# Loading the small inputs first on SyncE's queue, and a rewritten order of calls, in an attention and state-trace kernel

## The chip, the cores and the metric

The kernel runs on the 8 cores of one Trainium2 chip. Each core works on 4 of the 32 sequences and shares nothing with the others. The time is the device time in microseconds of the slowest core. Three runs of the kernel before gave 118.68, 120.72 and 123.74 us, a median of 120.72 us.

## The reference

For every sequence (256 positions, 256 channels), two steps with a residual each:

```python
bias = braak_embed[braak_stages]                 # one of 6 rows per sequence
q = x + bias
x = x + softmax(q @ key.T) @ key                 # key is also the value
# second step, on the new x
ctx   = causal_ema(x, tau_ctx)
gated = x * sigmoid([x, ctx] @ Wg.T + bg)
h1    = gelu(x @ Wn1.T + bn1)
mod   = 0.5 + sigmoid(h1 @ Wn2.T + bn2)          # 32 modulations
traces   = causal_ema(gated * mod[d], tau_raws[d])   # for each d of 32
temporal = sum_d traces[d] * softmax(blend)[d]
out = (gelu(x @ Ws.T + bs) * sigmoid(temporal @ Wt.T + bt)) @ Wo.T
x = x + layernorm(out) * gamma + beta
```

Here `causal_ema` is `h = alpha * h + input`, with `alpha` from the raw time constant. Products that need more than the fast format gives are made from a high part (the value rounded to fp32r) and a low part (what is left), in three matmuls.

## The kernel before

A core takes its 4 sequences in two pairs. `P` is 128 partitions, `NB` = 2 sequences in a pair, `S` = `D` = 256, `CT` = 2 blocks of 128 channels. All five engines have their instruction list written out by hand: each block (`sync`, `gpsimd`, `scalar`, `tensor`, `vector`) first defines small functions and then calls them in a fixed order. `first`, `second`, `last` and `final` are the functions for four overlapping stages, and a number behind them is a sequence, a channel block or a unit. An engine never overtakes: what stands behind a wait waits too. Engines meet in semaphores only.

The program runs so:

- **Start.** VectorE turns the stage numbers `stI` into the one-hot `hot` (L1474, L1476). TensorE multiplies it with the 6 embedding rows `emb` (L964 for the first pair, L971 for the second). VectorE subtracts `xT` from the first result to get the (negated) queries (L1489). `spin` (L978) is a matmul on zeros that keeps TensorE active.
- **First pair's attention.** `scores` (L1070), minimum by row (`least`, L1630), exponentials (`exps`), transposes, a split into `probTh` and `probTl` (L1643), `attend` (L999 to L1001), `residual` (L1655), and transposes of the new x. `blend_weights` (L1510) makes the tile that the transposes for `wrep` need.
- **First pair's gates.** The running context (`context`, L1718), the hidden layer, modulations and gates (L1170 to L1213). It ends in `ms` (L1685) and the gated values `gT` (L1735).
- **Near units.** Within chunks of 16 steps, the traces are a table `near` (16 powers of the decay rates times the blend weights) times `ms`: `near_unit` and `near_rows` on TensorE (L1039, L1053), a product with `gT` on VectorE (L1552, L1572), sums on GpSimd (`add`, L451, `add_rows`, L461) and two on VectorE. What goes from chunk to chunk runs through `states` and `far_rows`. Under the near units of the first pair lies the second pair's attention, under those of the second pair the first pair's output. The last 12.5 us are the second pair's output.

The table `near` is in high and low parts too. ScalarE makes the 16 high parts (`near_high`, L635). VectorE makes low parts 0 to 7 (`near_low`, L1523): 0 to 4 read the blend row from PSUM (`nearP`), 5 to 7 from SBUF (`wrep`). GpSimd makes 8 to 15, in two steps (L378 and L387).

SyncE's queue carries the large loads (L284 to L312). ScalarE's queue issues four small ones before ScalarE does anything else (`load_small`, L580 to L583): the columns, `blend`, the stage numbers (broadcast to 128 partitions) and the 6 embedding rows. In DRAM, `x_chn` and `f_chn` have the channel block outside of the sequence, so that one sequence's `xT` is two runs of 1 KB on each partition.

## Time and profile before

| | us |
|---|---|
| three runs | 118.68, 120.72, 123.74 |
| the profiled execution | 119.61 |
| its span on the slowest core, 6 | 117.8 |
| spans of the eight cores | 114.3 to 117.8 |

| engine, core 6 | busy us | share |
|---|---|---|
| TensorE matmul (PE) | 96.3 | 82% |
| VectorE (DVE) | 84.9 | 72% |
| GpSimd (POOL) | 72.0 | 61% |
| ScalarE (ACT) | 57.1 | 48% |

The span runs from the first to the last instruction of a core; the time has 1.8 us around it. The page cuts the span in 40 slices of 2.94 us and gives the busy tenths of each engine:

```profile
PE   6205999299999482989969999999999799999910
DVE  0004607939699999589999998997648998278471
DMA  1699999860000000000000000000000000001213
```

TensorE does next to nothing in slices 1 and 2, while the DMA engines are filling up, is full from slice 4 on with few exceptions, and thins out in the last two. The averages of the table hide this: each stage has a bound of its own.

### The profile page before, as it was taken

The page shows a single profiled execution, that of the slowest core. Times are in us where ns is not written, and L with a number is a line of the kernel's source. Part 1 is how long each engine was busy: PE and PEld are TensorE (multiplying, and loading weights), DVE is VectorE, ACT ScalarE, POOL GpSimd, SP SyncE. Part 2 cuts the span into 40 slices and gives each one's busy share as a digit, 9 for nine tenths or more (in the row PEclk, how much of TensorE's full clock was granted, in tenths as well). Part 3 has the DMA queues.
Part 4 walks back from the last instruction along what each step waited for, and adds up shares of the span by engine and source line. Part 5 has one row for each costly group of instructions (what it writes and reads, how often), then busy time and mean ns, then how long its engine had stood idle before and what let it go on. Part 6 is the DMA issues. An engine that isn't in the chain of part 4 may idle for free.

```text
span 117.8 us, 1789 instructions; the slowest of 8 cores (114.3 to 117.8 us)
## 1 busy us (share of the span) xinstructions
PE 96.3 (82%) x553; PEld 80.6 (68%) x553; DVE 84.9 (72%) x162; ACT 57.1 (48%) x146; POOL 72.0 (61%) x85
## 2 busy tenths in 40 slices
PE   6205999299999482989969999999999799999910
PEld 2004576179799472968848799989989599997800
DVE  0004607939699999589999998997648998278471
ACT  0500295099995995667649696800230620203520
POOL 5000009737996292259999888678888688762050
PEclk9999999999999998599999999999999999999995
DMA  1699999860000000000000000000000000001213
GB/s 3 97 251 291 312 313 344 223 187 20 6 3 0 3 0 0 0 0 0 6 0 0 0 3 0 6 0 0 0 0 0 8 3 0 0 0 71 107 51 127
DMA packets 3989, 7.17 MB, mean 61 GB/s; under 512 B 774, under 2 KB 1932, under 8 KB 3980
## 3 DMA queue, kind: packets, MB, share of 16 engines
q1 hardware_dynamic: 3536, 7.01, 20.5%
q10 hardware_dynamic: 444, 0.05, 0.3%
q8 instruction: 4, 0.07, 0.2%
q14 instruction: 5, 0.04, 0.1%
HBM read 6.01 MB, written 1.05 MB: 60 GB/s over the span
## 4 chain that ended last, share of the span: by engine, by line
PE 59%; DVE 21%; DMA 7%; issue 7%; ACT 2%; ACTq 1%; POOLq 1%; DVEq 0%; POOL 0%
DMA stI<-in_stage 7%; PE nearP L1053 6%; PE recP L1148 5%; PE attP L1070 4%; PE nearP L1039 4%; DVE prod L1510 3%; PE tailP L1122 3%; PE attP L1122 3%; PE tailP L1112 3%; PE tailP L978 2%; PE tailP L1286 2%; PE recP L1245 2%; PE attP L999 2%; DVE recP L1718 2%; PE recP L1010 2%
## 5 line engine op out<-in xcount | busy, mean ns | idle before, releaser
L461 POOL TENSOR_TENSOR acc<-acc,prod 128x416 f32<-128x416 f32 (+12 forms) x26 | 17.0, 655 | 5.5 <-POOL acc L461 3.2
L1572 DVE TENSOR_TENSOR prod<-nearP,gT 128x480 f32<-128x480 f32 (+14 forms) x30 | 11.8, 417 | 6.7 <-PE nearP L1053 5.6
L451 POOL TENSOR_TENSOR acc<-acc,prod 128x832 f32<-128x832 f32 (+12 forms) x13 | 14.8, 1141 | 1.7 <-POOL acc L451 1.5
L1053 PE MATMUL nearP<-ms,near 128*128 128x128 f32 (+4 forms) x64 | 12.0, 302 | 0.8 <-DVE prod L1572 0.8
L1039 PE MATMUL nearP<-ms,near 128*128 128x256 f32 (+4 forms) x32 | 9.7, 376 | 3.1 <-DVE ms L1685 2.6
L1552 DVE TENSOR_TENSOR prod<-nearP,gT 128x448 f32<-128x448 f32 (+11 forms) x22 | 10.5, 509 | 2.1 <-PE nearP L1039 2.1
L430 POOL TENSOR_TENSOR knl<-kn,knh 128x512 fp32r<-128x512 f32 x2 | 2.5, 1264 | 15.6 <-ACT knh L676 15.6
L1053 PEld LDWEIGHTS nearP<-ms,near 128*128 128x128 f32 x64 | 9.4, 190 | 2.3 <-DVE prod L1572 1.5
L1039 PEld LDWEIGHTS nearP<-ms,near 128*128 128x128 f32 x32 | 5.3, 196 | 5.0 <-DVE ms L1685 2.8
L1148 PE MATMUL recP<-gn,lv 128*128 128x256 f32 x32 | 8.3, 386 | 0.5 <-ACT gn L704 0.5
L387 POOL TENSOR_TENSOR near<-Hw,near 128x512 fp32r<-128x512 f32 x4 | 6.0, 1498 | 3.5 <-ACT near L635 3.5
L964 PE MATMUL nearP<-gn,hot 6*128 6x256 f32 x4 | 2.1, 669 | 6.4 <-DVE hot L1476 6.4
L635 ACT ACTIVATE near<-wrep,evenless 128x256 fp32r<-128x256 f32 x16 | 7.3, 504 | 0.0
L978 PE MATMUL tailP<-still 128*128 128x512 bf16 x17 | 6.4, 496 | 1.0 <-DVE still L1467 1.0
L704 ACT COPY gn<-recP 128x512 f32<-128x512 f32 x4 | 2.4, 594 | 9.2 <-PE recP L1010 9.2
L484 POOL TENSOR_TENSOR lv<-mN,leave 128x512 f32<-128x512 f32 x4 | 6.1, 1514 | 0.7 <-ACT mN L843 0.7
L1148 PEld LDWEIGHTS recP<-gn,lv 128*128 128x128 f32 x32 | 5.6, 190 | 1.2 <-issue 0.7
L964 PEld LDWEIGHTS nearP<-gn,hot 6*128 6x128 f32 x4 | 1.2, 318 | 7.5 <-DVE hot L1476 7.3
L1630 DVE TENSOR_REDUCE negmax<-attP 128x2 f32<-128x512 f32 x4 | 2.8, 688 | 4.4 <-PE attP L1070 4.4
L378 POOL TENSOR_TENSOR Hw<-wrep,y 128x512 f32<-128x512 f32 x4 | 4.1, 1042 | 2.7 <-ACT wrep L598 2.7
L1070 PE MATMUL attP<-kT,xT 128*128 128x256 f32 x16 | 5.8, 542 | 0.0
L697 ACT ACTIVATE prob<-attP,negmax 128x256 f32<-128x256 f32 x8 | 3.7, 469 | 4.1 <-DVE negmax L1630 4.0
(218 smaller groups left out, 312.9 us busy)
## 6 DMA issues: line engine op xcount, KB each, us to landing
out<-y SPq DMA_DIRECT2D x4, 256.0 KB, 2.1
prod<-in_weights SPq DMA_DIRECT2D x1, 640.0 KB, 12.7
xT<-in_x_chn SPq DMA_DIRECT2D x2, 256.0 KB, 7.3
kT<-in_f_chn SPq DMA_DIRECT2D x2, 256.0 KB, 8.4
kn<-in_f_pos SPq DMA_DIRECT2D x2, 256.0 KB, 9.1
gT<-in_x_chn SPq DMA_DIRECT2D x1, 512.0 KB, 9.7
xn<-in_x_pos SPq DMA_DIRECT2D x2, 256.0 KB, 12.6
y<-in_f_chn SPq DMA_DIRECT2D x1, 512.0 KB, 13.1
```

What stands on the lines that cost most here:

```text
L451: pool.tensor_tensor(d, d, src, ALU.add).then_inc(near_pool, 1)
L461: pool.tensor_tensor(d, d, src, ALU.add).then_inc(near_pool, 1)
L484: pool.tensor_tensor(lv[:, at], mN[:, at].unsqueeze(2).to_broadcast(each), leave[:, :, :].unsqueeze(1).to_broadcast(each), ALU.mult).then_ ...
L635: act.activation(near[:, j, :], wrep[:, :], ACT.Copy, scale=evenless[:, j:j + 1]).then_inc(c_nearhi, 1)
L978: pe.matmul(bank, still[:, :], still[:, :].unsqueeze(1).to_broadcast([P, N // P, P]), start=True, stop=True)
L1039: ins = pe.matmul(p[:, at:at + CHN * k], near[:, j, t * P:(t + 1) * P], ms[:, pr, :].rearrange("p (c k) -> p c k", k=CH)[:, :, 0:k], start ...
L1053: ins = pe.matmul(p[:, t * n:(t + 1) * n], near[:, j, t * P:(t + 1) * P], ms[:, pr, of(b)].rearrange("p (c k) -> p c k", k=CH)[:, :, 0:k], ...
L1070: ins = pe.matmul(attP[:, b, t * S:(t + 1) * S], q[:, k, b, t * P:(t + 1) * P], f[:, k, b, :], start=(k == 0), stop=(k == CT - 1))
L1122: ins = pe.matmul(tail[:, b, t * D:(t + 1) * D], soma[:, pa, k, at], WoF[:, k, :], start=(k == 0), stop=(k == CT - 1))
L1148: ins = pe.matmul(recP[:, i % 2, (m % 2) * D:(m % 2 + 1) * D], lv[:, b * ST + m * REP // CS, at:at + REP, :].rearrange("p c n -> p (c n)") ...
L1552: dve.tensor_tensor(dst, src, gv, ALU.mult).then_inc(near_dv, 1)
L1572: dve.tensor_tensor(dst, src, gv, ALU.mult).then_inc(near_dv, 1)
```

## The change

**Loads.** ScalarE issues none. `columns` now holds what `blend` and `wn2` held (202 numbers for each partition), and is the first transfer on SyncE's queue. The embedding and the stage numbers follow the first `xT`, and the stage numbers go to 6 partitions, not 128. `x_chn` and `f_chn` have the sequence outermost, so a sequence is one run of 2 KB for each partition. The first weights come before the second pair's x, the soma weights behind it.

**Low parts.** `IN_PSUM` is 12: VectorE makes low parts 0 to 11 from PSUM, GpSimd 12 to 15.

**Orders.** ScalarE, TensorE, VectorE and GpSimd have new call orders. `first_gates` has a wait of its own on the low parts of x2.

```diff
@@ tables and tiles @@
-        Wn2, Wn2h, Wn2l = sb("Wn2", [P, REP * NT]), sb("Wn2h", [P, REP * NT], F32R), sb("Wn2l", [P, REP * NT], F32R)
+        blT = cols[:, 3 * CT + 4:3 * CT + 4 + CT * NT].rearrange("p (t n) -> p t n", n=NT)
+        Wn2 = cols[:, 3 * CT + 4 + CT * NT:]
+        Wn2h, Wn2l = sb("Wn2h", [P, REP * NT], F32R), sb("Wn2l", [P, REP * NT], F32R)
-        stI = sb("stI", [P, B], I32)
+        stI = sb("stI", [NSTAGE, B], I32)
-        xT = sb("xT", [P, CT, NB, S])
+        xT = sb("xT", [P, NB, CT, S])
-        PLAIN = CH // 2
-        IN_PSUM = PLAIN - 3
+        IN_PSUM = CH // 2 + 2 * CT
@@ sync @@
-                sp.dma_start(xT[:, :, b, :], x_chn[0][:, :, b]).then_inc(xT_in[b], 16)
+                sp.dma_start(xT[:, b], x_chn[0][:, b]).then_inc(xT_in[b], 16)
+                sp.dma_start(stI[:, :], stage.partition_broadcast(NSTAGE)).then_inc(stage_in, 16)
+                sp.dma_start(emb[0:NSTAGE, :], embed).then_inc(embed_in, 16)
+                sp.dma_start(cols[:, :], columns).then_inc(cols_in, 16)
@@ gpsimd @@
             keys_low(0)
+            gate_weights()
+            mods_weights()
             keys_low(1)
             queries()
-            near_powers(8)
-            near_powers(10)
             hidden_weights_low()
-            near_powers(12)
-            gate_weights()
-            near_powers(14)
             gate_weights_low(0)
             gate_weights_low(1)
+            near_powers(12)
+            near_powers(14)
@@ scalar @@
-                act.dma_start(cols[:, :], columns).then_inc(cols_in, 16)
-                act.dma_start(blT[:, :, :], blend).then_inc(blend_in, 16)
-                act.dma_start(stI[:, :], stage.partition_broadcast(P)).then_inc(stage_in, 16)
-                act.dma_start(emb[0:NSTAGE, :], embed).then_inc(embed_in, 16)
@@ scalar, order: second.exps and second.prob_high @@
-            second.exps(0)
             first.context_high(0)
...
-            second.prob_high(0)
-            near_high(5)
-            soma_weights_high()
...
             first.gate_tanh(1)
             first.first_keep_mods(0)
+            second.exps(0)
+            second.exps(1)
+            near_high(12)
+            second.prob_high(0)
@@ tensor @@
-                        if j < PLAIN:
+                        if j < IN_PSUM:
                             pe.wait_ge(c_near, j + 1)
...
                     if b == 0:
                         pe.wait_ge(w_low[0], 1)
                         pe.wait_ge(c_bias, 1)
+                    pe.wait_ge(x2l_dv, b + 1)
@@ tensor, order: second pair's attention @@
-            second.scores(1)
-            second.turn_prob(0)
             first.first_gates(0)
             first.first_gates(1)
...
             first.first_gates_context(1)
+            second.scores(1)
             second.near_unit(0)
             second.near_unit(1)
-            second.attend(0)
@@ vector @@
-                dve.scalar_tensor_tensor(out=near[:, j, :], in0=nearP[1][:, 0:D] if j < IN_PSUM else wrep[:, :],
+                dve.scalar_tensor_tensor(out=near[:, j, :], in0=nearP[1][:, 0:D],
```

Three places of the new lists, as the compiled programs have them (line, operation, out<-in, shape). First SyncE's queue from its first transfer, before:

```order
L284 DMA xT<-in_x_chn 128x2x256
L288 DMA kT<-in_f_chn 128x2x256
L284 DMA xT<-in_x_chn 128x2x256
L288 DMA kT<-in_f_chn 128x2x256
L292 DMA kn<-in_f_pos 128x512 x2
L308 DMA Wn<-in_wn 128x128
L300 DMA gT<-in_x_chn 128x1024
L304 DMA prod<-in_weights 128x1280
```

and now (`prod<-in_weights` is the first set of weights, `gT` the second pair's x):

```order
L314 DMA cols<-in_columns 128x202
L282 DMA xT<-in_x_chn 128x512
L310 DMA gn<-in_embed 6x256
L306 DMA stI<-in_stage 6x4
L282 DMA xT<-in_x_chn 128x512
L286 DMA kT<-in_f_chn 128x512 x2
L290 DMA kn<-in_f_pos 128x512 x2
L302 DMA prod<-in_weights 128x1280
L298 DMA gT<-in_x_chn 128x1024
```

Two transfers, 101 KB and 256 KB, now stand ahead of the embedding and the stage numbers in their queue.

Second, VectorE from the first queries on to the second row minimum. Before (L1510 is `blend_weights`, L1630 is `least`):

```order
L1502 TENSOR_REDUCE blM<-prod 128x2
L1503 TENSOR_SCALAR blM<-blM 128x2
L1489 TENSOR_TENSOR xT<-nearP0,xT 128x2x256
L1630 TENSOR_REDUCE negmax<-attP 128x2
L1508 RECIPROCAL blR<-blS 128x2
L1510 TENSOR_SCALAR prod<-prod,blR 128x128 x2
```

and now:

```order
L1486 TENSOR_TENSOR xT<-nearP0,xT 128x512 x2
L1499 TENSOR_REDUCE blM<-cols 128x2
L1500 TENSOR_SCALAR blM<-blM 128x2
L1505 RECIPROCAL blR<-blS 128x2
L1507 TENSOR_SCALAR prod<-cols,blR 128x128 x2
L1627 TENSOR_REDUCE negmax<-attP 128x2 x2
```

The blend weights stand ahead of both row minima, where they stood between them.

Third, VectorE from the first pair's context on to its gates (L1718 the running context, L1463 `halved_columns`, L1523 `near_low`, L1685 `ms`, L1735 `gT`). Before:

```order
L1718 SCALAR_TENSOR_TENSOR recP<-alphas,recP 128x256 x2
L1523 SCALAR_TENSOR_TENSOR near<-nearP1,y,near 128x256
L1463 TENSOR_SCALAR cols<-cols 128x5
L1718 SCALAR_TENSOR_TENSOR recP<-alphas,recP 128x256 x2
L1725 TENSOR_TENSOR ctxl<-recP,ctxh 128x2x256 x2
L1692 TENSOR_TENSOR hs<-nearP0,hs 64x512
L1630 TENSOR_REDUCE negmax<-attP 128x2
L1523 SCALAR_TENSOR_TENSOR near<-nearP1,y,near 128x256
L1643 TENSOR_TENSOR probTl<-attP,probTh 128x2x256
L1523 SCALAR_TENSOR_TENSOR near<-wrep,y,near 128x256 x3
L1685 SCALAR_TENSOR_TENSOR ms<-recP,ms 64x256
```

and now:

```order
L1715 SCALAR_TENSOR_TENSOR recP<-alphas,recP 128x256 x4
L1722 TENSOR_TENSOR ctxl<-recP,ctxh 128x2x256
L1520 SCALAR_TENSOR_TENSOR near<-nearP1,y,near 128x256
L1627 TENSOR_REDUCE negmax<-attP 128x2
L1520 SCALAR_TENSOR_TENSOR near<-nearP1,y,near 128x256
L1689 TENSOR_TENSOR hs<-nearP0,hs 64x512
L1722 TENSOR_TENSOR ctxl<-recP,ctxh 128x2x256
L1520 SCALAR_TENSOR_TENSOR near<-nearP1,y,near 128x256 x5
L1682 SCALAR_TENSOR_TENSOR ms<-recP,ms 64x256
L1520 SCALAR_TENSOR_TENSOR near<-nearP1,y,near 128x256 x2
L1682 SCALAR_TENSOR_TENSOR ms<-recP,ms 64x256
```

`halved_columns` has gone to the head of VectorE's list, the split of the second pair's probabilities and one row minimum have gone behind the gates, and four low parts have come in; all read PSUM.

## Rows read from the trace of the kernel before

**Rows 1.** Cores: span from the first to the last instruction, mean granted TensorE clock

```profile
core 4: 116.9 us, clock 0.928
...
core 6: 117.8 us, clock 0.972
```

**Rows 2.** Chain of waits that ended last: start us, us, what

```profile
1.61 8.02 DMA stI<-in_stage
...
10.15 2.07 PE nearP L964 x4
```

**Rows 3.** Timeline, core 6: start us, us, engine line op [idle before it <-releaser]

```profile
9.86 0.23 DVE L1476 TENSOR_SCALAR hot<-stF,rowF 128x4 f32<-128x4 f32 x1
...
15.06 2.14 ACT L618 COPY prod<-y 32x128 f32<-32x128 f32 x8
```

**Rows 4.** Timeline, core 4, the same instruction

```profile
8.96 0.23 DVE L1476 TENSOR_SCALAR hot<-stF,rowF 128x4 f32<-128x4 f32 x1
```

**Rows 5.** DMA issues on the page: tile, queue, count, KB each, median us to landing

```profile
prod<-in_weights SPq DMA_DIRECT2D x1, 640.0 KB, 12.7
xT<-in_x_chn SPq DMA_DIRECT2D x2, 256.0 KB, 7.3
...
cols<-in_columns ACTq DMA_DIRECT2D x1, 5.0 KB, 1.7
```

**Rows 6.** Window, core 6: us, engines busy (instructions), PEclk, DMA share, GB/s

```profile
4.00:7.00 3.00, 0.00 (x0) 0.00 (x0) 0.00 (x0) 0.42 (x2) 0.00 (x0) 1.00 0.84 162
```

**Rows 7.** Timeline, core 6, scores of the first pair

```profile
17.67 2.79 PE L1070 MATMUL attP<-kT,xT 128*128 128x256 f32 x9
...
17.93 2.49 POOL L430 TENSOR_TENSOR knl<-kn,knh 128x512 fp32r<-128x512 f32 x2 [15.61 <-ACT knh L676]
...
19.14 3.66 DVE L1510 TENSOR_SCALAR prod<-prod,blR 128x128 f32<-128x128 f32 x2
...
20.38 2.33 POOL L424 TENSOR_TENSOR gT<-bias,gT 128x1024 f32<-128x1024 f32 x1
22.72 0.68 DVE L1630 TENSOR_REDUCE negmax<-attP 128x2 f32<-128x512 f32 x1
```

**Rows 8.** Timeline of ScalarE, core 6, the first attended rows split

```profile
29.60 0.59 ACT L728 CAST x2h<-recP 128x512 fp32r<-128x512 f32 x1
30.08 0.51 ACT L635 ACTIVATE near<-wrep,evenless 128x256 fp32r<-128x256 f32 x1
```

**Rows 9.** Timeline, core 6, up to the first near unit

```profile
34.46 2.37 POOL L435 TENSOR_TENSOR knl<-soma,knh 128x1024 fp32r<-128x1024 f32 x1
34.57 2.29 DVE L1463 TENSOR_SCALAR cols<-cols 128x5 f32<-128x5 f32 x1
...
41.85 2.58 POOL L468 TENSOR_TENSOR x2b<-x2n,gamma_beta 128x1024 f32<-128x1024 f32 x1
...
46.27 1.19 PE L1039 MATMUL nearP<-ms,near 128*128 128x512 f32 x2 [2.63 <-DVE ms L1685]
```

**Rows 10.** L1523 by form: duration ns min/median/max, first and last start us

```profile
L1523 DVE SCALAR_TENSOR_TENSOR near<-nearP,y,near x5: 460/473/483, 26.8 to 40.7; 128x256 fp32r<-128x256 f32 x5
L1523 DVE SCALAR_TENSOR_TENSOR near<-wrep,y,near x3: 472/476/2604, 41.7 to 44.6; 128x256 fp32r<-128x256 f32 x3
```

**Rows 11.** Groups of VectorE by form: shapes, count | busy us, mean ns | idle before

```profile
L1630 DVE TENSOR_REDUCE negmax<-attP 128x2 f32<-128x512 f32 x4 | 2.8, 688 | 4.4 <-PE attP L1070 4.4
...
L1552 DVE TENSOR_TENSOR prod<-nearP,gT 128x480 f32<-128x480 f32 x2 | 1.3, 652 | 1.7 <-PE nearP L1039 1.7
```

**Rows 12.** Windows of core 6 by stage, columns as in the other windows

```profile
32.00:46.27 14.27, 10.16 (x78) 9.46 (x76) 13.60 (x20) 11.30 (x24) 9.07 (x7) 1.00 0.01 2
46.27:74.50 28.23, 26.85 (x157) 22.77 (x157) 25.95 (x50) 20.42 (x49) 23.11 (x17) 0.94 0.00 1
74.50:105.30 30.80, 30.01 (x198) 27.45 (x198) 23.64 (x46) 7.23 (x23) 24.53 (x34) 1.00 0.01 2
```

**Rows 13.** A window of core 6 in which the granted clock is low

```profile
46.50:49.50 3.00, 3.00 (x13) 2.82 (x14) 2.24 (x4) 2.56 (x6) 1.28 (x1) 0.50 0.00 0
```

More of the change, by code:

```diff
@@ L15, with build @@
 P = 128
-ORDER = ("x_pos", "f_pos", "x_chn", "f_chn", "stage", "embed", "blend", "columns", "rows", "wn2", "weights")
-def build(nc, x_pos, f_pos, x_chn, f_chn, stage, embed, blend, columns, rows, wn2, weights, out):
+ORDER = ("x_pos", "f_pos", "x_chn", "f_chn", "stage", "embed", "columns", "rows", "weights")
+def build(nc, x_pos, f_pos, x_chn, f_chn, stage, embed, columns, rows, weights, out):
     PAIRS, _, NB, ST, D = x_pos.shape
-    _, _, CT, _, S = x_chn.shape
+    _, _, _, CT, S = x_chn.shape
     B = PAIRS * NB
-    NT = blend.shape[2]
+    NT = (columns.shape[1] - 3 * CT - 4 - P) // CT
     NSTAGE = embed.shape[0]
```

320 lines of the change are left out of this document (160 added, 160 removed).

## The prediction

> **What bounds the kernel now.** I read the cores first: core 6 is the slowest, at 117.8 us [rows 1]. Its granted clock is no worse than on core 4, so what sets it apart must be looked for elsewhere. The page puts PE at 82% busy, but the 40 slices show where it is not: the first seven and the last two. So I cut the run into stages and asked of each which wait ends last.
>
> *Start, 0 to 9.9 us.* The chain of waits begins with the stage numbers: issued at 1.61 us, landed 8.02 us later [rows 2]. Only then does VectorE make `hot`, at 9.86 us [rows 3]. On core 4 this is at 8.96 us [rows 4]. The bias products (2.07 us for the first pair's) follow, then the scores. Nothing computes in the meantime, so the start is latency of loads.
>
> *Scores of the first pair, up to 22.7 us.* TensorE has both score tiles at 17.67 + 2.79 = 20.46 us, but the second row minimum starts at 22.72 us [rows 7]. In between VectorE is in two small instructions, L1510, for 3.66 us. The first ends where GpSimd's split of the keys ends (17.93 + 2.49 = 20.42), the second where GpSimd's queries end (20.38 + 2.33 = 22.71). They read SBUF while GpSimd does, and wait for it.
>
> *Gates of the first pair, 32.0 to 46.3 us.* VectorE is busy 13.60 of 14.27 us, more than any other engine [rows 12], so it is the bound. Two of its pieces are waits in disguise: `halved_columns`, 5 numbers for each partition, takes 2.29 us and ends with GpSimd's key split (34.46 + 2.37 = 36.83); and one `near_low` out of `wrep` takes 2604 ns where those out of PSUM take 460 to 483 [rows 9, 10], under GpSimd's L468 (41.85 + 2.58 = 44.43). TensorE idles 2.63 us and starts the first near unit at 46.27 us [rows 9].
>
> *Near units.* From 46.27 to 74.50 us PE is busy 26.85 and DVE 25.95 of 28.23 us: both nearly full. From 74.50 to 105.30 us PE is busy 30.01 of 30.80 us and alone is the bound [rows 12]. The last 12.5 us are a chain without alternatives.
>
> **The change, part by part**, against the profiled execution's own 119.61 us.
>
> *1. Small loads.* The stage numbers become 6 small pieces in place of 128, but stand behind 101 + 256 KB in SyncE's queue and are its fourth issue, near 2.7 us (0.73 us for the first, some 0.65 us for each). No row shows such a load. Bound from below: with nothing of its queue in its way it would need only the 1.7 us of today's columns [rows 5], and land at 4.4 us. Bound from above: it takes what one `xT` takes, 7.3 us [rows 5], so 10.0 us, a loss of 0.3 us against 9.66. In between: the engines moved 162 GB/s from 4 to 7 us [rows 6], so 366 KB (101 + 256 KB, in thousands of bytes) are through at 4 + 2.26 = 6.3 us. Landing comes later than the data: the first `xT` could be through by 5.6 us at this rate, and with 7.3 us from its issue to landing it is at 8.0 us; but that is a median of two, the first is the quicker, and small pieces of the other queue ran between. I add half of this lag, 1.1 us, and take 7.4 us: 2.3 us gained on core 6. On core 4, whose `hot` is 0.9 us earlier, it is 1.4 us; its span is 0.9 us shorter too, so both cores end alike. The columns, now 101 KB, land later than today's 5 KB, but nothing on the path asks for them before `hot` does. VectorE's `still`, and so TensorE's first spins, wait behind the columns, in time in which TensorE idles anyway. **2.3 us, from -0.3 to 5.3.**
>
> *2. Blend weights ahead of the row minima.* They now run before GpSimd has keys to split, and the second minimum starts when its scores are there: 22.72 - 20.46 = **2.2 us**. The blend exponentials now stand behind 17 small copies on ScalarE, where 8 of them take 2.14 us [rows 3]: some 4.5 us from the powers on, which are there 1.5 us after `hot`. With a microsecond for the exponentials that is 7 us after `hot`, and the first minimum comes 8.5 us after it (18.34 against 9.86 us). No loss from there, with 1.5 us to spare.
>
> *3. VectorE before the gates.* Out of its 14.27 us go: `halved_columns`, 2.29; the hold on the low part, 2.60 - 0.47 = 2.13; one minimum and the split of the second pair's probabilities, each over 512 numbers for each partition out of PSUM, 2 x 0.69 [rows 11]; a reciprocal of a few numbers, some 0.2. That is 6.0 us. In come four low parts from PSUM, 4 x 0.473 = 1.9 us [rows 10]. Net 4.1 us. Against it stands ScalarE: `x2_high` starts at 29.60 us, right behind a full list [rows 8], and now has two more high parts (0.51 us each at most) and the soma weights ahead of it, less the 0.3 us of `Wn2h`. It slips by some 1.1 us, and the second `x2_high`, which today is held by a high part that moves away, by 0.6 us. **3.4 us**, from 1.5 (ScalarE becomes the bound all the way) to 4.1.
>
> *4. Near units of the first pair.* VectorE takes over the minimum, the split and the reciprocal: 1.5 us more. Today it idles 1.7 us for a near unit [rows 11] that stood behind `attend`, at a granted clock of 0.50 in this stretch, which is 1.2 GHz, after TensorE's idle time [rows 13], and 0.4 us elsewhere. With scores in the gap that idle time is nearly gone, and `attend` comes later. GpSimd has two tables of 1.5 us less to make. 2.1 - 1.5 = 0.6; I take **0.5 us**, from -4 (rival B) to 1.8.
>
> *5. Everything else.* Second pair's near units: the same matmuls, full PE: 0. New orders there can shorten the 0.79 us in which PE idles, no more. The weights come before other loads; the first ones (12.7 us to land [rows 5]) are now waited for by GpSimd ahead of the second key split. They may land as late as today, 19.6 us, before `attend` waits: from there GpSimd needs 3.2 us, and `attend` for the second sequence is due at 22.9 us. Cost 0. The extra wait in `first_gates` asks for what `first_hidden` has already waited for.
>
> Sum: 2.3 + 2.2 + 3.4 + 0.5 = 8.4 us. 119.61 - 8.4 = **111.2 us**. The median of the three runs, 120.72, is 1.1 us above the profiled one, and their spread is 5 us: 112.3 us would be as fair an outcome.
>
> **The rivals.**
>
> *A. The start gains nothing.* The stage numbers have left a queue of their own, where they had only small pieces about them, for a queue with 357 KB ahead. If these land as the first `xT` does now, the four issues of start-up give back all of part 1: 119.61 - 6.1 = 113.5 us. For: every transfer of SyncE's queue takes over 7 us to land. Against: today that queue shares the engines with 128 pieces of 16 bytes and 128 of 256 bytes, which go. The Trainium skill, DMA: Bandwidth & Descriptors, section Queues, rings and completion order, has each DMA engine take turns between the queues that have work and go through one queue in order; it would put the stage numbers behind all of the 357 KB, and take their turns from them; by it the sum would be this rival's 113.5 us. No row of this profile shows it, as both queues are at work from the start. The chance rests on the rows: 0.17.
>
> *B. The second pair's attention comes too late.* Its exponentials wait behind both gate tanhs and a table load, and `turn_prob`, `attend(0)` and `attend(1)` stand in TensorE's list ahead of near units. If each of the three stalls TensorE for one ScalarE and one VectorE step (0.59 + 0.69 us), VectorE soon lacks near units: 3.8 us back. 111.2 + 0.5 + 3.8 = 115.5 us. For: both engines are nearly full there, no slack to catch up. Against: there are 2 to 3 units between these steps, 0.65 us of VectorE each. Chance 0.16; with A as well, 0.02, 117.8 us.
>
> *C. More is gained.* The stage numbers land at 5 us, and PE's idle time in the second pair's units goes: 111.2 - 2.4 - 0.8 = 108.0 us. Chance 0.08.
>
> *D. Slower: the clock.* With fewer pauses the near units run denser, and the granted clock falls for long. At 0.50 a stretch does half the work, so every 2 us of it cost 1. The gain is gone after 17 us at 1.2 GHz, and the kernel is over 2% slower after 22 us. If all of PE's 26.85 us of work under the first pair's units ran so, and today only 3 us do, it would be 111.2 + 24 = 135 us. For: the clock does fall once on the slow core. Against: it fell after an idle stretch [rows 9, 13], and in 30.8 us of nearly full PE it is 1.00 [rows 12]. Chance 0.02.
>
> **How the numbers follow.** Forecast 0.55, A 0.17, B 0.16, A and B 0.02, C 0.08, D 0.02. The likeliest case gives 111.2 us. The range takes C's edge and B's: 108.0 to 115.7 us. A run of this kernel can tell about 2% from no change, 2.4 us: faster is under 118.3 us. All but D, the joint case in part, and what I have not thought of lie there: faster 0.92, within 2% 0.05, slower 0.03.
>
> **What would show it.** Right: `hot` at 7 to 8 us on every core; the two blend instructions under 0.4 us each and the second minimum at once behind its scores; `halved_columns` ahead of GpSimd's first key split; every `near_low` below 0.5 us; the first near unit at about 38 us (46.27 - 2.3 - 2.2 - 3.4 = 38.4) with the clock at 1.00; 27 to 28 us from there to the second pair's units; then 43 us as before. Wrong: `hot` at 9 us or later (A); PE idle ahead of `turn_prob` or `attend` (B), a first stage of near units over 29 us; a granted clock of 0.50 for over 5 us (D); a wait of GpSimd for the first weights that `attend` then waits for.

## The result and the profile after

The changed kernel takes 109.1 us (median of 4 runs, 108.9 to 109.4), the kernel before 118.7, 119.4, 120.7 and 123.7 us beside it. Some executions of any kernel take some per cent longer, most of them with a low clock on one die; ratios, intervals and the times of b_all, a_bcast and a_pool leave them out. The ratio of the changed kernel is 0.917, with a 95% interval of 0.910 to 0.923: about 10 us less. The forecast was 111.2 us with a range of 108.0 to 115.7. The time lies in the range, 2.1 us below the forecast. The changed kernel's profiled execution is at 108.94 us, 10.7 us below that of the kernel before (119.61).

First the page, and the cores; core 5 is now the slowest:

```profile
span 107.2 us, 1783 instructions; the slowest of 8 cores (105.6 to 107.2 us)
...
PE 94.1 (88%) x553; PEld 78.7 (73%) x553; DVE 76.6 (71%) x166; ACT 56.3 (53%) x146; POOL 65.2 (61%) x81
...
PEclk9999999999999999999999999999999999999999
```

```profile
core 5: 107.2 us, clock 0.999
core 6: 105.6 us, clock 0.999
```

Before, the cores' spans lay 3.5 us apart (114.3 to 117.8, [rows 1] has two of them), now 1.6 us. The granted clock has no low slice.

The chain of waits begins as in [rows 2], with the stage numbers (start, us, what), and the page's DMA issues (tile, queue, KB each, us to landing) answer [rows 5]:

```profile
2.14 4.02 DMA stI<-in_stage
```

```profile
xT<-in_x_chn SPq DMA_DIRECT2D x2, 256.0 KB, 3.7
...
cols<-in_columns SPq DMA_DIRECT2D x1, 101.0 KB, 2.0
```

From issue to landing it is 4.02 us instead of 8.02, and `hot` is at 6.38 us. `xT` needs 3.7 us in place of 7.3, although three loads and 107 KB have joined its queue. On the eight cores it is 3.1 to 4.4 us in place of 5.5 to 7.7. The data also starts to flow earlier than on core 6 before. Windows of that core, and then of core 5 now (columns as in [rows 6]):

```profile
1.00:4.00 3.00, 2.72 (x6) 0.71 (x6) 0.15 (x1) 1.06 (x1) 1.28 (x9) 1.00 0.30 4
```

```profile
1.00:4.00 3.00, 0.95 (x3) 0.28 (x3) 0.24 (x3) 1.40 (x3) 1.27 (x9) 1.00 0.61 138
4.00:7.00 3.00, 0.86 (x3) 0.35 (x2) 0.70 (x6) 0.00 (x0) 0.00 (x0) 1.00 0.77 160
```

Scores and row minima of the first pair (timeline, core 5), against [rows 7]:

```profile
11.18 5.45 PE L1066 MATMUL attP<-kT,xT 128*128 128x256 f32 x16
...
12.71 0.48 DVE L1507 TENSOR_SCALAR prod<-cols,blR 128x128 f32<-128x128 f32 x2
...
14.84 0.69 DVE L1627 TENSOR_REDUCE negmax<-attP 128x2 f32<-128x512 f32 x1 [1.65 <-PE attP L1066]
...
16.67 0.69 DVE L1627 TENSOR_REDUCE negmax<-attP 128x2 f32<-128x512 f32 x1 [1.14 <-PE attP L1066]
```

The two blend instructions take 0.48 us together in place of 3.66, and the second minimum follows its scores at once. Then the small instructions of [rows 9, 10], by line: ns min/median/max, first and last start.

```profile
L1460 DVE TENSOR_SCALAR cols<-cols x1: 172/172/172, 2.8 to 2.8; 128x5 f32<-128x5 f32 x1
```

```profile
L1520 DVE SCALAR_TENSOR_TENSOR near<-nearP,y,near x12: 471/477/485, 20.5 to 35.3; 128x256 fp32r<-128x256 f32 x12
```

`halved_columns` takes 172 ns in place of 2289, and all twelve low parts take 471 to 485 ns; there is no 2604 any more.

To compare stages I cut both runs at VectorE's own marks: second minimum, first product of the near units, first product of the second pair's near units, end. The windows of before (core 6), and of after (core 5), with columns as in [rows 12]:

```profile
22.72:47.46 24.74, 20.40 (x140) 17.76 (x141) 21.23 (x37) 20.57 (x45) 15.69 (x13) 0.98 0.12 31
47.46:75.10 27.64, 26.27 (x161) 22.37 (x159) 25.32 (x50) 19.85 (x50) 22.65 (x18) 0.96 0.00 1
75.10:117.80 42.70, 36.54 (x225) 32.40 (x223) 30.49 (x60) 9.93 (x32) 27.16 (x40) 0.96 0.07 26
```

```profile
16.67:37.49 20.82, 20.22 (x140) 16.93 (x139) 17.09 (x35) 19.84 (x42) 14.20 (x10) 1.00 0.35 113
37.49:64.40 26.91, 25.86 (x164) 21.54 (x162) 26.23 (x53) 17.94 (x43) 19.15 (x15) 1.00 0.00 1
64.40:107.20 42.80, 36.53 (x225) 32.52 (x223) 28.46 (x60) 10.26 (x34) 26.96 (x41) 1.00 0.07 25
```

With `hot` 3.5 us earlier (9.86, 6.38) and 2.6 us less from there to the second minimum (12.86, 10.29), the gates' stage 3.9 us shorter (24.74, 20.82), the near units 0.7 us shorter (27.64, 26.91) and the rest 0.1 us longer, the sum is 10.6 us, the difference of the two spans.

The same marks on all eight cores of one profiled execution of each kernel, medians over the cores in us (the last column is the number of cores whose granted clock fell between two microseconds before the near units and the second pair's):

| kernel | `hot` | to 2nd minimum | to near units | to second pair's | to the end | cores with a fall |
|---|---|---|---|---|---|---|
| before | 8.8 | 12.9 | 24.7 | 27.6 | 42.7 | 7 |
| b_loads | 5.5 | 10.7 | 24.8 | 27.6 | 42.7 | 5 |
| b_blend | 8.7 | 10.3 | 24.5 | 26.4 | 42.8 | 1 |
| b_hold | 8.9 | 10.6 | 21.3 | 27.2 | 42.7 | 0 |
| b_defer | 8.8 | 10.6 | 21.2 | 29.9 | 42.7 | 8 |
| b_all | 5.8 | 10.5 | 21.2 | 27.1 | 42.8 | 0 |
| b_first | 3.9 | 12.9 | 24.7 | 27.6 | 42.8 | 6 |
| after | 5.6 | 10.2 | 20.8 | 26.9 | 42.8 | 0 |
| a_actq | 5.5 | 11.1 | 20.8 | 26.9 | 42.8 | 0 |
| a_bcast | 6.0 | 10.0 | 20.8 | 26.9 | 42.8 | 0 |
| a_runs | 6.1 | 10.0 | 20.8 | 26.9 | 42.8 | 0 |
| a_first | 2.4 | 12.6 | 20.8 | 26.9 | 42.8 | 0 |
| a_pool | 5.6 | 9.9 | 20.8 | 26.9 | 43.1 | 0 |
| a_best | 2.4 | 11.9 | 20.8 | 26.9 | 43.0 | 0 |

(The second column has two values where the blend instructions stand between the minima: on some cores only one of the two waits, as on core 5 before, where both take 1.83 us. The number of such cores differs from execution to execution, so the median of this column differs between kernels that have the same order here.) b_all, a_actq, a_bcast and a_runs have no ratio, and ran at another time than the changed kernel, so a difference of some tenths of a microsecond in their times is not settled.

### The profile page after: what moved, and what is told of

Its sections match the earlier page's. It is cut to its first block, busy times and chain, and to the rows that moved or that the text cites. A ratio compares the mean times of both kernels' runs of the same rounds, so it can differ in the third digit from the quotient of the medians.

```text
span 107.2 us, 1783 instructions; the slowest of 8 cores (105.6 to 107.2 us)
## 1 busy us (share of the span) xinstructions
PE 94.1 (88%) x553; PEld 78.7 (73%) x553; DVE 76.6 (71%) x166; ACT 56.3 (53%) x146; POOL 65.2 (61%) x81
## 4 chain that ended last, share of the span: by engine, by line
PE 45%; DVE 19%; ACT 10%; POOL 9%; issue 8%; DMA 4%; POOLq 1%; SPq 1%; DVEq 1%; ACTq 0%
POOL acc L469 8%; PE attP L1066 5%; PE nearP L1049 4%; DMA stI<-in_stage 4%; PE tailP L1118 3%; PE attP L1108 3%; PE recP L1144 3%; PE nearP L1035 3%; PE tailP L1283 3%; DVE near L1520 3%; ACT near L632 2%; DVE prod L1549 2%; PE tailP L974 2%; PE nearP L960 2%; PE tailP L1108 2%
## 5 line engine op out<-in xcount | busy, mean ns | idle before, releaser
L1049 PE MATMUL nearP<-ms,near 128*128 128x128 f32 (+4 forms) x64 | 11.9, 303 | 0.0
L1549 DVE TENSOR_TENSOR prod<-nearP,gT 128x448 f32<-128x448 f32 (+11 forms) x22 | 10.6, 515 | 0.4 <-PE nearP L1035 0.2
L492 POOL TENSOR_TENSOR lv<-mN,leave 128x512 f32<-128x512 f32 x4 | 5.4, 1358 | 7.4 <-ACT mN L806 7.4
L1035 PE MATMUL nearP<-ms,near 128*128 128x256 f32 (+4 forms) x32 | 8.6, 356 | 0.2
L974 PE MATMUL tailP<-still 128*128 128x512 bf16 x17 | 5.9, 451 | 3.0 <-DVE still L1464 3.0
L753 ACT ACTIVATE prob<-attP 128x256 f32<-128x256 f32 x4 | 1.5, 380 | 11.7 <-PE attP L1118 11.7
L1663 DVE TENSOR_TENSOR Hw<-recP,wrep 128x512 f32<-128x512 f32 x8 | 5.2, 682 | 0.7 <-PE recP L1144 0.7
L1066 PEld LDWEIGHTS attP<-kT,xT 128*128 128x128 f32 x16 | 4.5, 282 | 1.2 <-issue 0.3
L745 ACT ACTIVATE tailP<-tailP,cols 128x256 f32<-128x256 f32 x4 | 1.6, 444 | 7.1 <-PE tailP L1108 7.1
L1520 DVE SCALAR_TENSOR_TENSOR near<-nearP,y,near 128x256 fp32r<-128x256 f32 x12 | 5.2, 477 | 0.1
```

The lines of the kernel that those rows point to most:

```text
L492: pool.tensor_tensor(lv[:, at], mN[:, at].unsqueeze(2).to_broadcast(each), leave[:, :, :].unsqueeze(1).to_broadcast(each), ALU.mult).then_ ...
L974: pe.matmul(bank, still[:, :], still[:, :].unsqueeze(1).to_broadcast([P, N // P, P]), start=True, stop=True)
L1035: ins = pe.matmul(p[:, at:at + CHN * k], near[:, j, t * P:(t + 1) * P], ms[:, pr, :].rearrange("p (c k) -> p c k", k=CH)[:, :, 0:k], start ...
L1049: ins = pe.matmul(p[:, t * n:(t + 1) * n], near[:, j, t * P:(t + 1) * P], ms[:, pr, of(b)].rearrange("p (c k) -> p c k", k=CH)[:, :, 0:k], ...
L1066: ins = pe.matmul(attP[:, b, t * S:(t + 1) * S], q[:, b, k, t * P:(t + 1) * P], f[:, b, k, :], start=(k == 0), stop=(k == CT - 1))
L1520: dve.scalar_tensor_tensor(out=near[:, j, :], in0=nearP[1][:, 0:D], scalar=powers[:, j:j + 1], in1=near[:, j, :].bitcast(F32), op0=ALU.mul ...
```

## The experiments

### Parts of the change on the kernel before

**b_loads**, all the new loads, no call order:

```diff
@@ ScalarE
-            load_small()
@@ SyncE
+            load_columns()
             load_xT(0)
-            load_kT(0)
+            load_embedding()
+            load_stages()
             load_xT(1)
+            load_kT(0)
```

> The kernel before with the new loads only: the columns packed with the blend and modulation weights, the small loads first on SyncE's queue, stage numbers for 6 partitions, sequence outermost, weights earlier. All call orders stay old. My theory (the start of all eight cores is the landing time of the loads, and everything else keeps its distance): hot goes from 9.86 to about 6.4 us, the second row minimum from 22.7 to about 19.3 us, and the time falls by 3.3 to 3.5 us, to about 116.5 us. Rival 1 (the gain at the start is eaten later by a wait that the old order has in it, such as the keys' split on GpSimd or the later columns): hot at 6.4 us, but under 1.5 us off the time. Rival 2 (the loads gain only together with the new orders): hot stays above 8 us.

Measured 116.4 us (ratio 0.975, 0.966 to 0.983), 3.3 us less. `hot` goes from 8.8 to 5.5 us, and the stages from the second minimum on keep their lengths. The stage up to it is 12.8 us on three cores, the two slowest among them, as it is on most cores before; on the other five the two blend instructions take only 1.6 to 2.2 us together. My theory held; the loads need no new order to pay.

**b_blend**:

```diff
-            first.least(0)
             blend_weights()
+            first.least(0)
             first.least(1)
```

> The kernel before with one call moved: VectorE makes the blend weights ahead of the first row minimum instead of between the two. My theory (the two small instructions wait for GpSimd's SBUF reads, and here GpSimd has none yet): each takes under 0.4 us, the second minimum starts at 20.5 us in place of 22.7, and the time falls by 2.2 us. Rival (the two minima are not what the chain waits for; ScalarE's exponentials or GpSimd's queries end later anyway): the minimum comes earlier and the time falls by under 1 us. Other rival (the blend exponentials on ScalarE are late, so VectorE stops ahead of the first minimum): the first minimum later than 18.3 us.

Measured 116.3 us (0.974, 0.965 to 0.983), 3.4 us less, of which the mechanism predicts 2.2. By line, and the stage of near units on two cores of the same execution (columns as in [rows 12]; core 0 first, then core 7):

```profile
L1510 DVE TENSOR_SCALAR prod<-prod,blR x2: 280/283/286, 15.6 to 15.8; 128x128 f32<-128x128 f32 x2
```

```profile
42.48:70.38 27.90, 26.64 (x157) 22.17 (x155) 26.32 (x49) 19.88 (x50) 21.83 (x18) 0.94 0.00 1
```

```profile
45.30:71.69 26.39, 25.21 (x157) 20.86 (x155) 25.59 (x50) 19.74 (x50) 22.65 (x18) 1.00 0.00 1
```

Both instructions are down from 1.36 and 2.38 us to 0.28, and the first minimum is no later. The rest is mostly the stage of near units. On core 0 the clock fell in it, on core 7 it did not, and the same work takes 27.90 against 26.39 us: 1.5 us. Half of this is not the clock itself. VectorE's first sum (L1580, of two inputs in SBUF) starts 4.29 us after the first product on core 0 and 3.52 us after it on core 7, and then takes longer as well, since it runs into another GpSimd instruction (core 0, then core 7):

```profile
46.77 2.18 DVE L1580 TENSOR_TENSOR acc<-acc,prod 128x960 f32<-128x960 f32 x1
```

```profile
48.82 1.41 DVE L1580 TENSOR_TENSOR acc<-acc,prod 128x960 f32<-128x960 f32 x1
```

That is 0.8 us each. Before, 7 of 8 cores had such a fall, here 1 of 8. So with this call the near units also lost some 1.2 us (27.6, 26.4). I had no term for that, and one profiled execution of each kernel doesn't show that the call is the cause.

**b_hold**, `halved_columns` early, and low parts 5 to 7 from PSUM:

```diff
-        IN_PSUM = PLAIN - 3
+        IN_PSUM = PLAIN
@@ VectorE's calls
             blend_max()
+            halved_columns()
@@
-            halved_columns()
```

> The kernel before with two edits: halved_columns is made behind blend_max, before GpSimd reads the keys, and low parts 5 to 7 are read from PSUM in place of SBUF. No work leaves VectorE. My theory (in the gates' stage VectorE is the bound and 2.29 + 2.13 us of its busy time are waits for GpSimd's SBUF reads): the first near unit starts some 4 us earlier, at 42.3 us, if ScalarE and TensorE keep up, at least 3 us earlier if they don't; time down by 3 to 4 us. Rival (another engine is as late as VectorE there, and the busy time was slack): every instruction gets short, but the first near unit moves by under 1.5 us, and so does the time.

Measured 115.7 us (0.968, 0.961 to 0.975), 4.0 us less. The forms of L1523, and the stage up to the first near product on core 7:

```profile
L1523 DVE SCALAR_TENSOR_TENSOR near<-nearP,y,near 128x256 fp32r<-128x256 f32 x8 | 3.5, 474 | 0.0
```

```profile
22.70:44.03 21.33, 20.48 (x145) 17.93 (x146) 16.90 (x35) 19.56 (x44) 14.63 (x13) 1.00 0.09 30
```

All eight low parts take 474 ns on average. Of 4.4 us of waits 3.4 us come out of the stage (24.7, 21.3): VectorE is busy only 16.9 us of it, TensorE (with its spins) 20.5 and ScalarE 19.6. VectorE is no longer the bound. The near units get 27.2 us without any fall of the clock, where b_blend has 26.4: a part of what the stage lost is given back there. It is the same kind of wait. VectorE's first sum and a GpSimd instruction now start within 0.1 us of each other, and whichever is first makes the other wait. On core 0 it is GpSimd, on core 1 VectorE:

```profile
43.58 1.28 POOL L387 TENSOR_TENSOR near<-Hw,near 128x512 fp32r<-128x512 f32 x1 [2.23 <-ACT near L635]
43.67 2.21 DVE L1580 TENSOR_TENSOR acc<-acc,prod 128x960 f32<-128x960 f32 x1
```

```profile
47.22 2.31 POOL L387 TENSOR_TENSOR near<-Hw,near 128x512 fp32r<-128x512 f32 x1 [2.23 <-ACT near L635]
47.22 1.16 DVE L1580 TENSOR_TENSOR acc<-acc,prod 128x960 f32<-128x960 f32 x1
```

The six cores whose sum takes 2.2 us or more need 27.1 to 27.2 us for the near units, the two with 1.16 us need 26.2.

**b_defer**, on top of b_hold:

```diff
@@ VectorE
-            second.least(1)
             near_low(4)
-            second.prob_low(0)
@@
             second.near_unit(1)
+            second.least(1)
+            second.prob_low(0)
@@ TensorE
-            second.attend(0)
             second.near_unit(2)
             second.near_unit(3)
+            second.attend(0)
```

> The kernel with the two holds taken out (as in the run before this one), and in addition the second minimum and the split of the second pair's probabilities moved behind near unit 1 on VectorE, with the attention product behind near unit 3 on TensorE. My theory (1.4 us leave the stage that VectorE bounds and come back in a stage where VectorE has 2 us of idle time): first near unit 1.0 to 1.4 us earlier than with the holds taken out alone, the time 0.5 to 1.4 us lower. Rival (the near units are as full as the gates' stage, so work that is moved there costs the same): no difference from the kernel without the holds. Other rival (the second pair's attention gets late and PE stops): slower than it by over 1 us.

Measured 118.6 us (0.991, 0.986 to 0.996): 2.9 us slower than b_hold. My theory fell, the second rival came true. On core 0, the stages and the longest waits (engine, line, for what: us, times, longest):

```profile
20.00:41.22 21.22, 20.33 (x141) 17.26 (x141) 15.79 (x33) 19.52 (x44) 16.89 (x13) 1.00 0.29 77
41.22:71.10 29.88, 27.23 (x158) 22.72 (x158) 26.90 (x51) 20.64 (x51) 21.83 (x18) 0.94 0.00 1
```

```profile
DVE x2n L1655 <- PE attP L1001: 2.4, 1, 2.4
...
DVE near L1523 <- ACT near L635: 1.0, 1, 1.0
```

VectorE has 1 us less to do before the near units and waits 1.0 us for ScalarE's high part instead: the stage is hardly shorter (21.2, 21.3). Behind it, `attend(0)` stands 2.4 us in VectorE's way, close to what rival B of the prediction has for three such places, and the clock falls on all cores. Work taken off VectorE gains nothing once it is not the bound; the changed kernel moves ScalarE's and TensorE's calls too.

**b_all**, the edits of b_loads, b_blend and b_hold in one kernel.

> The kernel before with the three edits together that brought it 3.3, 3.4 and 4.0 us each: the new loads, the blend weights ahead of the row minima, and no waits of VectorE for GpSimd's reads before the near units. No other call is moved: the minimum and split of the second pair's probabilities stay in the gates' stage, GpSimd still makes low parts 8 to 15, and the order of the second half is the old one. My theory now, with the run in which the deferral alone brought nothing (these three are the whole gain, and the other new orders net to nothing): 109.0 to 109.6 us, the first near unit within 1 us of the changed kernel's. Rival (the other orders carry at least 1.5 us, which the three do not reach, for instance as ScalarE becomes the bound of the gates' stage): 110.6 us or more.

Two of its four runs count, at 110.6 us each. That is some 9 us below the kernel before, and 1.5 us above the changed kernel. Between the slowest cores of both lie 0.4 us in the gates' stage, 0.2 in the near units (six of eight cores have the held sum of b_hold here, none of the changed kernel), 0.6 us up to `hot` (6.97, 6.38) and 0.4 us from there to the second minimum (10.74, 10.29). The rival's threshold is just met by the time. Stage by stage, though, all the other edits of order, the four more low parts and the deferral among them, are worth 0.6 us. The microsecond at the start comes from one slow core: the medians differ by 0.5 us there.

### What made the start slow

**b_first**, the kernel before, two lines moved:

```diff
             def load_small():
+                act.dma_start(stI[:, :], stage.partition_broadcast(P)).then_inc(stage_in, 16)
+                act.dma_start(emb[0:NSTAGE, :], embed).then_inc(embed_in, 16)
                 act.dma_start(cols[:, :], columns).then_inc(cols_in, 16)
                 act.dma_start(blT[:, :, :], blend).then_inc(blend_in, 16)
-                act.dma_start(stI[:, :], stage.partition_broadcast(P)).then_inc(stage_in, 16)
-                act.dma_start(emb[0:NSTAGE, :], embed).then_inc(embed_in, 16)
```

> The kernel before with the order of its four small loads on ScalarE's queue turned: stage numbers (still broadcast to 128 partitions) and embedding rows ahead of the columns and the blend row. Everything else is old. My theory, from the run with the small loads on ScalarE's queue again (a load of many pieces waits for the loads ahead of it in its own queue, and the 8.02 us were mostly the columns and the blend row ahead of it, 6.3 us to land): the stage numbers land 4 us or less after their issue, hot at 6.5 us or earlier, first queries then wait for xT; the time falls by 1 to 3 us. Rival (128 pieces of 16 bytes beside the 2 KB pieces of the other queue are slow wherever they stand): hot no more than 1 us earlier, about 119 us.

Measured 115.9 us in two runs (0.968, 0.958 to 0.979), 3.9 us less: as much as all the new loads, within the noise. Chain of waits, and the DMA issues:

```profile
1.14 5.00 DMA gn<-in_embed
```

```profile
stI<-in_stage ACTq DMA_DIRECT2D x1, 2.0 KB, 3.1
...
cols<-in_columns ACTq DMA_DIRECT2D x1, 5.0 KB, 5.9
```

The stage numbers, still 128 pieces, land in 3.1 us in place of 8.0 (on the eight cores 2.7 to 5.4 in place of 5.7 to 8.0), and it is the columns that now take 5.9 us instead of 1.7. So most of the 8.02 us of [rows 2] was the place behind two other loads of 128 pieces in a queue that shared the engines with SyncE's. The rival fell. TensorE now starts with the landing of the embedding rows (1.14 + 5.00 us).

**a_actq**, the changed kernel, its three small loads on ScalarE's queue:

```diff
@@ ScalarE, first
+            act.dma_start(cols[:, :], columns).then_inc(cols_in, 16)
+            act.dma_start(stI[:, :], stage.partition_broadcast(NSTAGE)).then_inc(stage_in, 16)
+            act.dma_start(emb[0:NSTAGE, :], embed).then_inc(embed_in, 16)
@@ SyncE
-            load_columns()
             load_xT(0)
-            load_embedding()
-            load_stages()
```

> The changed kernel with its three small loads (columns, stage numbers for 6 partitions, embedding rows) issued from ScalarE's queue again, ahead of ScalarE's work, and none of them on SyncE's. My theory (what counts is that 128 + 128 small pieces went; the queue itself counts little, since the first xT then goes first on its queue, and the engines are shared): hot within 1 us of the changed kernel's 5 to 6 us, time within 1 us of 109.1. Rival (the queue is the point: a load on a second queue has to wait for its turns behind the large pieces of the first, so it lands late as before): hot at 8 us or later and 111.5 us or more.

Measured 110.0 us (109.2 to 110.2, 4 runs), 0.9 us above the changed kernel, with `hot` as early. The DMA issue and, on core 0, the chain:

```profile
cols<-in_columns ACTq DMA_DIRECT2D x1, 101.0 KB, 5.5
```

```profile
0.72 3.81 DMA cols<-in_columns
```

What is late is the columns: 3.0 to 5.5 us on the eight cores against 1.9 to 3.2 us where they are first on SyncE's queue. VectorE halves them before anything else, and TensorE's first `spin` waits for that. My theory held and the rival fell: the queue is not the point for 6 pieces; for a load of 128 pieces it is.

**a_bcast**, stage numbers to 128 partitions again:

```diff
-        stI = sb("stI", [NSTAGE, B], I32)
+        stI = sb("stI", [P, B], I32)
-                sp.dma_start(stI[:, :], stage.partition_broadcast(NSTAGE)).then_inc(stage_in, 16)
+                sp.dma_start(stI[:, :], stage.partition_broadcast(P)).then_inc(stage_in, 16)
-                link(dve.tensor_copy(stF[:, :], stI[:, :]))
+                link(dve.tensor_copy(stF[:, :], stI[0:NSTAGE, :]))
```

> The changed kernel with the stage numbers broadcast to 128 partitions again (128 pieces of 16 bytes in place of 6), of which 6 are read. Same queue and place. My theory (small pieces each cost an engine a turn, 8 a DMA engine, so some tenths of a microsecond): hot 0.3 to 1 us later, time up by as much. Rival (the number of pieces is what made the old load take 8.02 us from issue to landing): hot 2 us or more later, 111 us or more. Other rival (it counts for nothing): hot and time unchanged within 0.3 us.

```profile
stI<-in_stage SPq DMA_DIRECT2D x1, 2.0 KB, 5.4
```

`hot` is 0.4 us later in the median of the cores and 1.4 us on the slowest (7.74 us). The one run that counts took 109.2 us, the profiled execution, in which that core came late, 111.0. The first rival fell. A small cost, seen on single cores; its size in the time is not settled.

**a_runs**, channel block outermost in DRAM again:

```diff
-        return np.asarray(v).reshape(B // NB, NB, S, D // P, P).transpose(0, 4, 1, 3, 2)
+        return np.asarray(v).reshape(B // NB, NB, S, D // P, P).transpose(0, 4, 3, 1, 2)
```

> The changed kernel with the channel block outermost in DRAM again, so that one sequence of xT or keys is 256 runs of 1 KB and not 128 of 2 KB; the second pair's x and keys go in two transfers each. My theory (the engines move bytes at nearly the same rate with either run, as the first seven microseconds of the kernel before moved up to 200 GB/s with 1 KB runs): hot within 0.5 us, time within 0.7 us. Rival (the longer run is what took the xT's landing from 7.3 to 3.7 us after its issue): xT takes over 5.5 us to land, hot and the first scores 1.5 us later or more, 110.5 us or more.

(The second pair's x and keys go in two transfers each.) Measured 109.8 us (109.2 to 110.1), 0.7 us above the changed kernel, with `hot` 0.5 us later: within what my theory allowed. From the timeline of the changed kernel, and then of this one, SyncE's issue of the first `xT`, and `xT` to landing:

```profile
1.17 0.42 SPq L282 DMA_DIRECT2D xT<-in_x_chn  x1
```

```profile
1.17 0.62 SPq L282 DMA_DIRECT2D xT<-in_x_chn  x1
```

```profile
xT<-in_x_chn SPq DMA_DIRECT2D x2, 256.0 KB, 4.4
```

The issue takes 0.62 us with 256 runs of 1 KB and 0.42 us with 128 of 2 KB, and everything behind in the queue shifts; to landing it is 4.4 us against 3.7. So of the 3.6 us by which `xT` lands sooner than before (7.3, 3.7), the longer runs are 0.7.

### Past the changed kernel

**a_first**:

```diff
+            load_stages()
+            load_embedding()
             load_columns()
             load_xT(0)
-            load_embedding()
-            load_stages()
@@ VectorE
-            halved_columns()
             clear()
             one_hot()
+            halved_columns()
```

> The changed kernel with the stage numbers and embedding rows as the first two issues of SyncE's queue, ahead of the columns and of xT, and VectorE's one-hot ahead of the halved columns. My theory (hot is at the landing of the stage numbers, and what stands ahead of them in the queue, 357 KB, is 2 to 3 us of it): they land at 2.7 to 3.2 us, hot by 3.5 us on every core; then xT (landing near 5.3 us) and the keys (8 to 9 us) become the bound, so only 1 to 2 us of it reach the end: 107.1 to 108.1 us. Rival (the load's own latency, not its place, is what it waits for): hot within 0.5 us of today's, no change. Other rival (the start is bound by the keys as well): hot early, but the first scores and the time unchanged, 109.1 us.

Measured 108.0 us (107.7 to 108.5, 6 runs; ratio to before 0.902, 0.898 to 0.907): 1.1 us better than the changed kernel's 109.1, and no run of the one reaches a run of the other. `hot` is at 2.37 us on all eight cores. The chain names what bounds the start now:

```profile
2.89 6.43 DMA kT<-in_f_chn
```

The scores start when the keys are there, at 9.46 us on that core. Of the 3.2 us that `hot` gained (5.6, 2.4), 2.4 are lost to that on the way to the second minimum (10.2, 12.6).

**a_pool**, with `residual_beta` and the first `inverse_root` moved to the end of GpSimd's list:

```diff
@@ GpSimd
-            second.residual_beta()
-            last.inverse_root(0)
@@ behind the last sum
+            last.inverse_root(0)
             last.inverse_root(1)
+            second.residual_beta()
@@ VectorE, too
-            last.weigh_states(0, 1)
             last.add_own_rows(1, 1)
-            last.near_rows(1, 4)
             last.add_own_rows(1, 2)
+            last.weigh_states(0, 1)
+            last.near_rows(1, 4)
```

(and the gates and finish of the two last halves in turn)

> The changed kernel with a lighter GpSimd chain ahead of the last gates: residual_beta (2.4 us) and the first inverse_root behind the last sum, and VectorE's own two sums of the last block made earlier, so that GpSimd's chain of sums starts earlier; on VectorE gate and finish of the two halves in turn. My theory (the changed kernel's last part is a chain of GpSimd's sums from 84.3 to 95.4 us, which took back 1.6 us that TensorE had): the last temporal product starts 1 to 2 us earlier and the time falls by as much, to 107.1 to 108.1 us. Rival (GpSimd's chain is followed at once by a chain of VectorE or TensorE that is as late): no change within 0.5 us.

Measured 108.9 us (108.6 to 109.6, 5 runs): no change. Of the changed kernel, GpSimd's chain and what follows it:

```profile
84.27 1.02 POOL L469 TENSOR_TENSOR acc<-acc,prod 128x416 f32<-128x416 f32 x1 [1.68 <-DVE acc L1586]
...
95.15 0.27 POOL L469 TENSOR_TENSOR acc<-acc,prod 128x32 f32<-128x32 f32 x1 [0.17 <-POOL acc L469]
...
96.06 0.87 DVE L1617 SCALAR_TENSOR_TENSOR y<-y,rstd,x2b 128x256 f32<-128x256 f32 x2
...
96.20 1.99 PE L1108 MATMUL tailP<-acc,last_weights 128*128 128x256 f32 x8 [0.89 <-DVE acc L1593]
```

And of a_pool:

```profile
96.42 2.35 POOL L476 TENSOR_TENSOR x2b<-x2n,gamma_beta 128x1024 f32<-128x1024 f32 x1
96.79 2.65 DVE L1617 SCALAR_TENSOR_TENSOR y<-y,rstd,x2b 128x256 f32<-128x256 f32 x2
...
100.10 1.99 PE L1118 MATMUL tailP<-last_weights,soma 128*128 128x256 f32 x8 [1.18 <-DVE soma L1600]
```

GpSimd's last sum came 1.0 us earlier and TensorE made its last temporal product in one piece from 93.34 us. But `residual_beta` (L476) now reads SBUF for 2.35 us just where VectorE makes two small products (L1617) whose inputs are in SBUF: they take 2.65 us in place of 0.87, and the last output product starts at 100.10 us, after TensorE's 1.18 us of waiting for VectorE. The wait that this change takes out at the front, I put in at the end.

**a_best**, a_first with a_pool's edits.

> Both edits of the two runs before this one in one kernel. My theory (one acts before the near units, the other behind them, and the middle is a full TensorE): the gains add, 105.5 to 106.8 us. Rival (the earlier start finds the later loads not yet there, or brings the clock down in between): no better than the better one of the two.

Measured 108.2 us (108.1 to 108.7), not better than a_first. It holds the gain of a_first and none from a_pool. The best of these kernels is a_first.

## Why the prediction came out as it did

1. **Small loads: the direction right, the size too small.** I had the stage numbers land at 7.4 us, 2.3 us earlier. They landed at 6.16 us (2.14 + 4.02), with `hot` at 6.38 us on the slowest core and 4.8 to 6.4 on all: 3.5 us between the slowest cores and 3.3 us in time (b_loads). The failing step is the start of the data. I took 162 GB/s from [rows 6] and let the 366 KB begin with that window, at 4 us. That rate came out right (160 GB/s from 4 to 7 us). But core 6 of the kernel before, which I had read, moved only 4 GB/s from 1 to 4 us, and the changed kernel 138 GB/s, which is 414 KB by 4.0 us. By that rate, as an estimate, the 366 KB were through at 3.7 us (1 + 366 / 138) and not at 6.3. Against that stands the lag up to landing, which I had halved to 1.1 us and which comes out at 2.5. The two errors partly cancelled. Why core 6 started so late is open: with the same small pieces core 0 before moved 79 GB/s in the same window. Rival A fell. The place within a queue decides when a small load lands: 8.02 us became 3.1 in b_first, and `hot` went from 6.38 to 2.37 us in a_first, where only its load, the embedding rows and `halved_columns` changed places. The Trainium skill (DMA: Bandwidth & Descriptors, section Queues, rings and completion order) has an engine take turns between queues and go through one queue in order; the second half of that rule agrees with both runs, and the 113.5 us that I took from it were too high since the loads ahead became quicker as well.

2. **Blend weights: right.** The second minimum stands at once behind its scores and the stage lost 2.6 us where I had 2.2. That most falls of the clock are gone with it (1.2 us in b_blend alone) I had not seen; no core of b_hold or b_all shows such a fall either, so in the changed kernel it doesn't add.

3. **VectorE before the gates: 3.9 us for 3.4, by a different split.** My 6.0 us out and 1.9 us in were right as work: VectorE's busy time fell from 21.23 to 17.09 us, 4.1 us. But b_hold shows 3.4 us of it from the two waits alone, with nothing moved, and b_defer nothing for the moved minimum and split. The step that failed is the net of moved work: I priced it in VectorE's time alone, less a slip of ScalarE. Without the two waits TensorE and ScalarE are the fuller engines (20.5 and 19.6 of 21.3 us in b_hold, 20.2 and 19.8 of 20.8 in the changed kernel), and all that was moved is worth 0.5 us. The chain of waits of the changed kernel runs over ScalarE from 20.2 to 31.0 us and only then over VectorE; the one of b_defer runs over TensorE until 36.6 us and then over ScalarE. Which of the two sets the length no run separates. The mechanism of the waits is shown three times more, by b_blend, by the first sum in b_hold and, unwanted, by a_pool. The Trainium skill, SBUF — State Buffer, section Who interferes with whom, says the same: a VectorE instruction with two SBUF inputs, or in its two-port mode, excludes a GpSimd instruction that reads SBUF, whoever comes first holds on to the end, and one with a single SBUF input outside that mode goes free. L1523 fits it: one of three from `wrep` took 2604 ns, under a GpSimd instruction, and none of those from PSUM more than 485, the other input in SBUF in all of them. So do the sums of b_hold. L1463 and L1510 have one SBUF input and were held too, and no row shows in which mode they ran.

4. **Near units: 0.7 us for 0.5, with one term too large and one missing.** I had VectorE lose 2.1 us of its own idle time and take in 1.5 us of work. Its idle time fell by 1.6 us (27.64 - 25.32, then 26.91 - 26.23), and its busy time rose by only 0.9. The 0.6 us that are missing there are a wait that I hadn't seen: its second sum takes 1.70 us before and 1.08 now. The idle time belonged to the fall of the clock: cores without a fall need 26.4 us with the old order (b_blend) and 26.9 with the new one, so there the moved work costs 0.5 us, and the gain is against the 27.6 us of a core with a fall. Rival B did not come true in the changed kernel, but b_defer lost 2.7 us much in its way, where it has 3.8.

5. **Everything else: nil, as said.** From the second pair's near units to the end it is 42.7 and 42.8 us. Inside, TensorE's near products are over 1.1 us earlier, and a chain of GpSimd's sums up to 95.4 us takes it back; I had looked only at TensorE there. Rival C's second half, 0.8 us of idle time, therefore did not come.

Against rival C the forecast was the worse number: 109.1 us is 2.1 from 111.2 and 1.1 from 108.0. Rival D did not show: the granted clock was 1.00 through all near units of the changed kernel.

Open are why the clock fell on 7 of 8 cores before and on 1 of 8 with b_blend although TensorE idles 2.6 us before the near units in both, and whether the slow start of one core of b_all is more than chance.

## What to carry to other kernels

Issue first what the first computation waits for: the order of a few small loads in one queue was worth 3.9 us here, as much as the new queue, sizes and order together (3.3 us). Where a small VectorE instruction takes as long as a GpSimd instruction beside it, move it ahead of GpSimd's or read its input from PSUM before taking work away from VectorE; and ask the same of every instruction that you move to GpSimd's end. When the bound engine is relieved, look for the next fullest engine in the same stage before counting the whole relief.

## What the runs showed of the hardware

- A load of 128 pieces of 40 bytes takes 1.7 us to land as the first of its queue and 5.9 us as the third, with another queue at work (before, b_first); 101 KB in 128 pieces take 1.9 to 3.2 us on the eight cores as first on the only queue at work (after) and 3.0 to 5.5 us as first on the second of two (a_actq).
- SyncE's own issue of a transfer of 256 KB took 0.42 us with 128 runs and 0.62 us with 256.
- A GpSimd and a VectorE instruction with two SBUF inputs that start within 0.1 us of each other: the later one waits for the earlier. VectorE's sum takes 2.21 us in place of 1.16, or GpSimd's product 2.31 in place of 1.28 (b_hold, cores 0 and 1).
- A stretch of 3.4 us of granted clock 0.50 in a stage of nearly full TensorE came with 1.5 us more (b_blend, cores 0 and 7), of which 0.8 us had arisen when VectorE's first sum started, and 0.8 us came from GpSimd, which held that sum longer. It followed an idle TensorE before the near units, but the same idle time did not bring it on every core.
